# A four-block graph network: weights of the last residual split earlier, and the last attention taken apart differently

### What does this kernel compute?

```python
x = _layernorm(x + L0(x, edges), axis=-1)      # 3 message layers, 8-head attention
x = _layernorm(x + L1(x, src, dst), axis=-1)   # 12-head graph attention
x = _layernorm(x + L2(x, edges), axis=-1)      # two single-head convolutions, "c1" and "c2"
x = _layernorm(x + L3(x, edges), axis=-1)

def L3(x):
    h0 = x
    h = gat_conv(x, W1, heads=4, out=256)      # "g1"
    h = relu(layer_norm(h, g1, be1))
    h = h + (h0 @ Wr1 + br1)                   # "r1"
    h1 = h                                     # 128 x 1024
    h = gat_conv(h, W2, heads=1, out=768)      # "g2"
    h = layer_norm(h, g2, be2)
    return h + (h1 @ Wr2 + br2)                # "r2", the last residual
```

### Which lines change?

Units `U_R2 + 1` to `U_R2 + 3` of the last residual are copied and subtracted during c2 and just after it, two of the high parts into tiles that are free by then (`att_c1`, `pair`). The first unit of g2 is split before the maximum of the first pair of heads in g1, and in g1 the exponentials of the second pair go ahead of the copy of the first pair's transposed alpha. The bias rows of g1 move from among the residual products to the wait for x, where three of the warming products are left out; the transposes of x for g1 use other banks. In g2 the alpha is transposed after the first half of the residual, two products of the second half stand before the aggregation and the others, all with split weights, behind it; the two bias rows of the residual become one product over six partitions, which takes one more small transfer at the start. Epsilon is added to the first half's statistics instead of to the variance. x is added to the residual by VectorE before the aggregation is read.

```diff
-LATE = [*range(U_V, U_V + 3), *range(U_WO, U_WO + 3), *range(U_G1, U_R1), *range(U_G2, U_END)]
+LATE = [*range(U_V, U_V + 3), *range(U_WO, U_WO + 3), *range(U_G1, U_R1), *range(U_R2 + 1, U_END),
+        *range(U_G2, U_R2), U_R2]
...
+        def late_rounded(u, at, n):
+            if u in (U_R2 + 1, U_R2 + 2):
+                return (att_high if u == U_R2 + 1 else pair_high)[:, at:at + n]
+            return rounded(high_place(u) + at, n)
...
+                    g, at = ROW_AT["ln2b"]
+                    sp.dma_start(row3[ROW_BASE[g] + 3:ROW_BASE[g] + 6, ROW_AT["r2b"][1]:ROW_AT["r2b"][1] + D],
+                                 scratch[:, ROW_LEN[0] + at:ROW_LEN[0] + at + D]).then_inc(sem("rows_ready"), 16)
...
-            pe.wait_ge(sem("rows_ready"), 32)
+            pe.wait_ge(sem("rows_ready"), 48)
...
             def x_transposes(n):
-                keep_warm(G[0], W_BLOCK)
+                banks, filled = (G, A[2]) if n == 2 else (T, G[0])
+                if n == 2:
+                    first_rows(T, "g1b", 0, 512, stop=True)
+                keep_warm(filled, W_BLOCK - (3 if n == 2 else 0))
...
             pair_logits(1)
-            first_rows(T, "g1b", 0, 512, stop=True)
             residual([2])
...
-            second_residual(["high"])
+            second_residual(0, ["high"], range(6))
+            first_rows(A[0:2], "g2b", 0, HALF)
             logits(G[0], 1, "g2")
-            second_residual(["low"])
-            residual_rows(0)
-            pe.matmul(A[2][:, 0:HALF], ident[:, :], x[:, 0:HALF], start=False, stop=True).then_inc(sem("r2_proj"), 1)
+            second_residual(0, ["high"], range(6, K3))
+            second_residual(0, ["low"])
+            residual_rows(0).then_inc(sem("r2_proj"), 1)
             residual_rows(1)
-            first_rows(A[0:2], "g2b", 0, HALF)
             alpha_transposes(G[1], 1, "g2")
-            tail_products("high", range(3))
+            second_residual(1, ["high"], range(2))
             pe.wait_ge(sem("conv_alphaT"), CONV["g2"] + 1)
...
-            tail_products("high", range(3, K3))
-            tail_products("low features")
-            tail_products("low weights").then_inc(sem("r2_proj"), 1)
+            second_residual(1, ["high"], range(2, K3))
+            second_residual(1, ["low"]).then_inc(sem("r2_proj"), 1)
...
             late_high(U_G1 + 3)
+            late_high(U_R2 + 1)
             copy_h(A[2:4], HALF, 0, "c2")
             raw_logits(1, "c2")
             exponentials(1, "c2")
+            late_high(U_R2 + 2)
             copy_alphaT(1, "c2")
             copy_h(A[2:4], HALF, 1, "c2")
+            late_high(U_R2 + 3)
...
             copy_h(A[0:2], 512, 0, "g1")
+            late_high(U_G2)
             pair_raw(0)
             copy_h(A[0:2], 512, 1, "g1")
             pair_exponentials(0)
-            late_high(U_G2)
             pair_raw(1)
+            pair_exponentials(1)
             copy_pair_alphaT(0)
-            pair_exponentials(1)
             late_high(U_G2 + 1)
...
-            act.wait_ge(sem("r1_proj"), 2)
-            for u in range(U_R2, U_END):
-                late_high(u)
+            late_high(U_R2)
...
-            def row_variance():
-                step(v.bn_aggr(mv[:, :], stats[:, :]))
-                v.tensor_scalar(veps[:, :], mv[:, 1:2], EPS, None, ALU.add).then_inc(sem("ln_var"), 1)
+            def half_stats(half, src, n):
+                step(v.bn_stats(stats[:, 6 * half:6 * half + 6], src))
+                if half == 0:
+                    step(v.tensor_scalar(stats[:, 2:3], stats[:, 2:3], n * EPS, None, ALU.add))
+            def row_variance(n):
+                v.bn_aggr(mv[:, :], stats[:, :]).then_inc(sem("ln_var"), 1)
+                v.wait_ge(sem("ln_var"), n + 1)
...
-            attention(1, "c2", False, in_logits=(U_G1 + 3,))
+            attention(1, "c2", False, in_logits=(U_G1 + 3, U_R2 + 1))
+            late_low(U_R2 + 2)
             block_end(A[0:2], "c2_agg", LAYERS + 2)
...
+            late_low(U_R2 + 3)
...
             pair_diagonals(0)
+            late_low(U_G2)
             pair_maximum(0)
             terms_of(H3, "g1", 512, [1])
             pair_diagonals(1)
             pair_alpha(0)
             pair_maximum(1)
-            late_low(U_G2)
             pair_alpha(1)
...
             late_low(U_R2)
-            late_low(U_R2 + 1)
             terms_of(1, "g2", HALF)
...
-            attention(1, "g2", True, under_logits=lambda: tail_low(U_R2 + 2, 0, UNIT // 2))
-            tail_low(U_R2 + 2, UNIT // 2, UNIT)
-            tail_low(U_R2 + 3, 0, UNIT // 2)
-            tail_low(U_R2 + 3, UNIT // 2, UNIT)
+            attention(1, "g2", True)
+            v.wait_ge(sem("r2_proj"), 1)
+            step(v.tensor_tensor(x[:, 0:HALF], A[2][:, 0:HALF], x[:, 0:HALF], ALU.add))
...
-                v.wait_ge(sem("r2_proj"), half + 1)
+                step(v.scalar_tensor_tensor(x[:, s], norm[:, s], rstd[:, 0:1], x[:, s], ALU.mult, ALU.add))
                 if half == 1:
+                    v.wait_ge(sem("r2_proj"), 2)
                     step(v.tensor_tensor(x[:, s], A[3][:, 0:HALF], x[:, s], ALU.add))
-                step(v.scalar_tensor_tensor(x[:, s], norm[:, s], rstd[:, 0:1],
-                                            x[:, s] if half == 1 else A[2][:, 0:HALF], ALU.mult, ALU.add))
```

More of the change, by code:

```diff
@@ L67 @@
 POOL_LOWS = [U_G2 + 2, U_G2 + 3]
-TAIL_LOWS = [(U_R2 + 2, 0), (U_R2 + 2, UNIT // 2), (U_R2 + 3, 0), (U_R2 + 3, UNIT // 2)]
-LATE = [*range(U_V, U_V + 3), *range(U_WO, U_WO + 3), *range(U_G1, U_R1), *range(U_G2, U_END)]
+LATE = [*range(U_V, U_V + 3), *range(U_WO, U_WO + 3), *range(U_G1, U_R1), *range(U_R2 + 1, U_END),
+        *range(U_G2, U_R2), U_R2]
 def low_signal(u):
@@ L75, in low_signal @@
         return "pool_late_low", POOL_LOWS.index(u) + 1
-    assert u not in (U_R2 + 2, U_R2 + 3)
     return "late_low", [v for v in LATE if v not in POOL_LOWS].index(u) + 1
@@ L87, in high_place @@
         return (REGION + u - U_G1) * UNIT
-    if U_G2 <= u < U_END:
+    if U_G2 <= u < U_R2:
         return (u - U_G2) * UNIT
+    if u in (U_R2, U_R2 + 3):
+        return (RING - 1 if u == U_R2 else RING - 2) * UNIT
     return (REGION + u % REGION) * UNIT
@@ L183, in gnn_kernel @@
         h_nat = sb("h_nat", [P, D3])
-        pair = sb("pair", [P, 2, D])
+        pair, (pair_high,) = sb_under("pair", [P, 2, D], [("pair_high", [P, 2 * D], F32R)])
+        att_c1, (att_high,) = sb_under("att_c1", [P, 2 * D], [("att_high", [P, 2 * D], F32R)])
         agg_full = pair[:, 0, :].rearrange("p (k n) -> p k n", k=KC)
@@ L188, in gnn_kernel @@
         mv = sb("mv", [P, 2])
-        veps = sb("veps", [P, 1])
         mhalf = sb("mhalf", [P, 1])
@@ L237, in gnn_kernel @@
         V0 = 12 * P
-        att = {"c1": sb("att_c1", [P, 2 * D])[:, :], "c2": pair[:, :, :].rearrange("p a n -> p (a n)")[:, 0:2 * D],
+        att = {"c1": att_c1[:, :], "c2": pair[:, :, :].rearrange("p a n -> p (a n)")[:, 0:2 * D],
                "g1": part(V0, 2 * D3), "g2": part(V0 + 2 * D3, 2 * D)}
@@ L403, in reciprocal_deviation @@
                 pool.wait_ge(sem("ln_var"), n + 1)
-                pool.tensor_tensor(rstd[:, :], veps[:, :], mhalf[:, :], ALU.pow).then_inc(sem("ln_rstd"), 1)
+                pool.tensor_tensor(rstd[:, :], mv[:, 1:2], mhalf[:, :], ALU.pow).then_inc(sem("ln_rstd"), 1)
             def subtract_high(l, j):
@@ L422, in _ @@
                 pool.tensor_tensor(rounded(place(u), UNIT), ring[:, place(u):place(u) + UNIT],
-                                   rounded(high_place(u), UNIT).bitcast(F32), ALU.subtract
+                                   late_rounded(u, 0, UNIT).bitcast(F32), ALU.subtract
                                    ).then_inc(sem("pool_late_low"), 1)
@@ L489, in late_products @@
                         u = u0 + b // UNIT
-                        wh, wl = high_place(u) + b % UNIT, place(u) + b % UNIT
+                        wh, wl = late_rounded(u, b % UNIT, w), place(u) + b % UNIT
                         if ready is not None:
@@ L498, in late_products @@
                                 layer_unit(LAYERS, u % REGION)
-                            pe.matmul(bank_[:, 0:w], high[:, k, :], rounded(wh, w),
+                            pe.matmul(bank_[:, 0:w], high[:, k, :], wh,
                                       start=(k == 0 and not after_rows), stop=False)
@@ L502, in late_products @@
                         else:
-                            mm = pe.matmul(bank_[:, 0:w], low[:, k, :], rounded(wh, w), start=False,
+                            mm = pe.matmul(bank_[:, 0:w], low[:, k, :], wh, start=False,
                                            stop=(stop and k == chunks - 1))
@@ L768, in x_transposes @@
                         cc = half * HC + c
-                        mm = pe.transpose(T[half][:, c * P:(c + 1) * P], x[:, cc * P:(cc + 1) * P], ident[:, :])
+                        mm = pe.transpose(banks[half][:, c * P:(c + 1) * P], x[:, cc * P:(cc + 1) * P], ident[:, :])
```

(59 more changed lines are left out.)

### Where does the old version spend its time?

One profiled execution on the slowest core, in us unless ns is written; L12 is line 12 of the kernel. 1 busy time (PEld: TensorE's weight loads), 2 busy tenths in 40 slices (PEclk: granted clock), 3 DMA queues, 4 the chain that ended last, 5 costly groups with the idle time before them and its releaser, 6 DMA issues.

```text
span 255.6 us, 3564 instructions
## 1 busy us (share of the span) xinstructions
PE 237.8 (93%) x1318; PEld 189.9 (74%) x1328; DVE 201.6 (79%) x419; ACT 136.0 (53%) x206; POOL 35.5 (14%) x34
## 2 busy tenths in 40 slices
PE   7999989997999999999997999899999999999990
PEld 4587888787969996885884969675565578899770
DVE  0967999869986998799997788859842538979894
ACT  3155595767983799315563654972232215867100
POOL 4000000650065006500000000000000000092000
PEclk9999999999999999999997999999999999999997
DMA  7999999881988399999729545017063006600001
GB/s 266 405 342 363 421 412 408 332 341 33 383 339 297 104 364 422 412 404 386 324 92 420 231 150 222 0 56 296 0 246 124 0 3 235 258 3 0 1 0 62
DMA packets 12573, 58.52 MB, mean 229 GB/s; under 512 B 2630, under 2 KB 3078, under 8 KB 12422
## 3 DMA queue, kind: packets, MB, share of 16 engines
q1 hardware_dynamic: 12556, 58.30, 59.1%
HBM read 57.82 MB, written 0.47 MB: 228 GB/s over the span
## 4 chain that ended last, share of the span: by engine, by line
PE 58%; DVE 27%; issue 6%; ACT 5%; POOL 2%; POOLq 0%; DVEq 0%
PE bank L461 10%; PE bank L643 5%; PE bank L631 5%; PE bank L633 5%; DVE lows L1307 5%; PE bank L499 4%; DVE nodes L1454 3%; PE bank L501 3%; PE bank L434 3%; PE bank L503 3%; PE bank L891 3%; DVE highs L1486 3%; POOL rstd L404 2%; DVE norm L1365 2%; DVE lows L1486 1%
## 5 line engine op out<-in xcount | busy, mean ns | idle before, releaser
L1307 DVE TENSOR_TENSOR lows<-ring,highs 128x1536 fp32r<-128x1536 f32 x24 | 48.9, 2069 | 1.2 <-ACT highs L1015 1.1
L1015 ACT CAST highs<-ring 128x1536 fp32r<-128x1536 f32 x30 | 42.4, 1481 | 5.0 <-DMA ring<-in_stream 5.0
L631 PE MATMUL bank<-highs,act_parts 128*128 128x384 f32 x108 | 37.2, 345 | 2.4 <-DVE lows L1307 2.4
L633 PE MATMUL bank<-lows,act_parts 128*128 128x384 f32 x108 | 36.5, 338 | 0.0
L404 POOL TENSOR_TENSOR rstd<-veps,mhalf 128x1 f32<-128x1 f32 x9 | 4.9, 550 | 205.6 <-DVE veps L1357 205.6
L434 PE MATMUL bank<-warm 128*128 128x512 bf16 x86 | 24.3, 417 | 2.2 <-POOL warm L385 1.3
L461 PE MATMUL bank<-ring,actT 128*128 128x384 f32 x72 | 24.9, 497 | 0.0
L1078 ACT CAST lows<-ring 128x1536 fp32r<-128x1536 f32 x14 | 20.1, 1485 | 7.3 <-PE bank L503 5.3
L631 PEld LDWEIGHTS bank<-highs,act_parts 128*128 128x128 f32 x108 | 20.3, 188 | 3.7 <-DVE lows L1307 3.4
L410 POOL TENSOR_TENSOR lows<-ring,highs 128x1536 fp32r<-128x1536 f32 x6 | 20.8, 3472 | 10.4 <-DVE act_parts L1425 5.5
L461 PEld LDWEIGHTS bank<-ring,actT 128*128 128x128 f32 x72 | 13.8, 196 | 9.1 <-issue 1.1
(11 more groups left out here) (245 smaller groups left out, 463.4 us busy)
## 6 DMA issues: line engine op xcount, KB each, us to landing
ring<-in_stream SPq DMA_DIRECT2D x65, 768.0 KB, 7.1
ring<-in_edge SPq DMA_DIRECT2D x2, 768.0 KB, 8.2
region<-in_att SPq DMA_DIRECT2D x1, 1024.0 KB, 4.6
att_c<-in_att SPq DMA_DIRECT2D x1, 768.0 KB, 14.4
pair<-in_att SPq DMA_DIRECT2D x1, 768.0 KB, 9.1
region<-in_att SPq DMA_DIRECT2D x1, 768.0 KB, 6.5
ring<-in_edge SPq DMA_DIRECT2D x1, 640.0 KB, 10.8
x<-in_x SPq DMA_DIRECT2D x1, 384.0 KB, 3.1
```

The lines of the kernel that those rows point to most:

```text
L631: pe.matmul(bank_[:, 0:HALF], high, highs_r[:, b:b + HALF], start=False, stop=True, skip_group_check=True)
L633: mm = pe.matmul(bank_[:, 0:HALF], high, lows_r[:, b:b + HALF], start=False, stop=True, skip_group_check=True)
L1015: act.copy(highs_r[:, u], ring[:, u]).then_inc(sem("weight_high"), 1)
L1307: v.tensor_tensor(lows_r[:, u], ring[:, u], highs_r[:, u].bitcast(F32), ALU.subtract).then_inc(sem("weight_low"), 1)
```

### How long did it take before?

| what | value |
|---|---|
| measured time, median of 3 runs | 255.32 us (254.77 to 255.52) |
| profiled execution, its own time | 257.43 us |
| span of that execution in the trace | 255.6 us |
| TensorE busy | 237.8 us (93%) |
| VectorE busy | 201.6 us (79%) |
| ScalarE busy | 136.0 us (53%) |
| chain that ended last: TensorE, VectorE, issue, ScalarE | 58%, 27%, 6%, 5% |

### What was predicted before the run?

The prediction took VectorE and its list's order, not TensorE, to bound the end; 0.9 + 0.18 + 0.7 + 1.0 + 0.36 = 3.1 us, taken as 2.9 us, gave 252.4 us, range 251.3 to 254.0.

### What happened to the run time?

The edit saved 0.98% of the run time.

The kernel after takes 253.31 us (median of 20 runs, 252.24 to 254.86), the kernel before in the same sessions 255.93 us (20 runs, 254.77 to 258.61). The ratio is 0.9902, 95% interval 0.9876 to 0.9928: 2.5 us less, with an interval from 1.8 to 3.2 us. The forecast was 2.9 us. In both kernels ten of the 20 executions stand about 2 us above the other ten, in the kernel after mostly at a lower mean granted clock (0.985 to 0.988 against 0.991 to 0.995), and the kernels differ by 2.4 us in the lower half as in the upper.

What follows compares the result with a forecast made beforehand.

Steps and rivals of the forecast that it cites:

- sum of five terms: Whole kernel: 0.9 + 0.18 + 0.7 + 1.0 + 0.36 = 3.1 us saved, taken as 2.9 us for small waits.
- the epsilon step: Norms: 0.16 us leaves the chain between statistics and GpSimd, 0.18 us with its handover; 0.36 us in the layers.
- the last wait: End of the kernel: the second residual half, which VectorE waited for at 249.44 us, ends soon enough; no size given.
- Where the change acts, the end hangs on VectorE and not on TensorE: g1 and g2: VectorE and its list's order bound the end; low parts hold the chain 1.67 and 2.60 us in g2.
- The splits during the single-head convolutions cost nothing there: c2: units of about 1.7 us fit VectorE's idle 2.38 us before the maximum and 2.89 us before block end.
- Logits of the last convolution 0.7 us earlier: g2: terms start without the 1.67 us, but logits wait for six residual products and rows; about 0.7 us kept.
- about 1 us more between alpha and the statistics: g2, behind alpha: 2.60 us go, against one addition of x and the transposed alpha's way; about 1 us kept.
- The addition of x: g2, behind alpha: one addition of x was counted among the costs that leave about 1 us of 2.60 us.
- Second aggregation of the four-head convolution 0.9 us earlier: g1: second pair's exponentials start about 1 us earlier, bias rows leave TensorE's list there; second aggregation 0.9 us earlier.
- The forecast way to a slower kernel: c2: a late weight unit holds ScalarE's list; copies and block end wait about 3.5 us: 256.0 us; slower: 0.04.

### Why was the prediction right, and where its terms were off?

The kernel became 2.5 us faster (0.9902 of before, interval 0.9876 to 0.9928); 2.9 us were forecast as the sum of five terms.

**The main cause**, 1.6 of the 2.5 us, is that in the last convolution the lists of VectorE and of TensorE became shorter together. VectorE splits three of the four weight units of the last residual into high and low parts during the single-head convolutions and just behind them, where it was idle, instead of between the last convolution's projection and its norm. TensorE no longer adds x with a product of its own, as VectorE does that while it waits, and takes two products for the residual's bias rows instead of four. This part of the change alone shortened the last convolution from 22.83 to 21.54 us and the stretch from its norm to the last one from 4.88 to 4.57 us, where a wait for TensorE went (below), and left the single-head convolutions at 28.30 us. (A stretch goes from the start of GpSimd's power in one norm to that in the next.)

What the splits are worth without TensorE's shorter list was not measured. TensorE's timeline of the kernel before bounds it, here with that of the kernel with this part alone below it:

```profile
239.62 0.49 PE L844 MATMUL bank<-region,onesf 128*128 128x128 f32 x2 [0.23 <-DVE region L1598]
...
241.86 0.91 PE L987 MATMUL bank<-x,ident 128*128 128x384 f32 x2
242.70 0.82 PE L443 MATMUL bank<-row,ones 3*128 3x384 bf16 x4
...
244.15 1.55 PE L995 MATMUL bank<-h_nat,region 128*128 128x384 f32 x4
```

```profile
242.31 0.49 PE L977 MATMUL bank<-row,ones 6*128 6x384 bf16 x2
...
243.72 1.45 PE L992 MATMUL bank<-h_nat,region 128*128 128x384 f32 x4
```

VectorE's timeline with this part alone:

```profile
244.64 1.21 DVE L1353 BATCH_NORM_STATS2 stats<-bank 128x6 f32<-128x384 f32 x2 [1.37 <-PE bank L992]
...
249.26 0.56 DVE L1758 TENSOR_TENSOR x<-bank,x 128x384 f32<-128x384 f32 x1
```

The two halves' statistics of the last convolution in the chain of the kernel before:

```profile
245.24 0.47 DVE stats L1750
...
245.80 0.58 DVE stats L1750
```

Before, TensorE's list was as full as VectorE's. From the power before the convolution (224.05) to the end of the aggregation (245.70, the end of L995) TensorE waited once for another engine, 0.23 us, and the second half's statistics started 0.1 us behind that end, when VectorE had just come free. So the splits moved alone could have brought them forward by about 0.3 us, and TensorE's shorter list alone by less than 0.1 us, since VectorE reached the first half's statistics only at 245.24; both are estimates from these rows. With both, the way from the power to the end of the aggregation fell from 21.65 to 20.35 us (245.17 less 224.82), by as much as the stretch. With TensorE's old order put back in the changed kernel, where the x and bias products stay out of its list, 0.53 us of the gain went.

**Second cause:** the four-head convolution, 23.66 to 22.68 us when it is changed alone. The two parts add up: 1.57 and 0.96 us over the last four stretches, 2.53 us together, and 2.60 us with both in one kernel.

That 2.9 us came out so near to 2.5 is in part luck. Of the sum of 3.1 us, 0.54 us were the epsilon step's, which cost time instead, and 0.31 us came at the last wait, for which nothing was put down.

Point by point:

- *Where the change acts, the end hangs on VectorE and not on TensorE.* Half right. The chain before does pass through VectorE's splits, but TensorE's list lay close behind it: 0.23 us of waiting from the power before the last convolution to the end of its aggregation, and in the four-head convolution it was the chain as soon as ScalarE's list no longer was. Much of the gain came because the change also took products out of TensorE's list.
- *The splits during the single-head convolutions cost nothing there.* Right. VectorE's idle time before the maximum fell from 2.38 to 0.31 us and before the block end from 2.89 to 0.59 us, and both are still ended by another engine.
- *Logits of the last convolution 0.7 us earlier, about 1 us more between alpha and the statistics.* Near in size: 0.61 and 0.77 us in the kernel with this part alone. The addition of x, which was to cost part of the second, costs nothing, as VectorE then waits 1.37 us for the aggregation. The term was too large because that aggregation stands behind the transposed alpha's way through TensorE and ScalarE and two pairs of residual products; with three pairs there, and two more before the logits, the stretch was 0.53 us longer.
- *The last wait for TensorE was said to go, and nothing was put down for it.* It is worth 0.31 us (4.88 to 4.57 us): VectorE had waited 0.35 us there for the residual's second half. Two things took the wait away, and no run separates them. TensorE ends that half 2.33 us after the power instead of 2.45 (248.69 less 246.36, 249.33 less 246.88). And VectorE now normalises its second half first and adds the residual after that, so it reads the residual 2.90 us after the power (249.26 less 246.36) instead of 2.56 (249.44 less 246.88); in the old order about 0.2 us of waiting would be left, an estimate from these times.
- *Second aggregation of the four-head convolution 0.9 us earlier.* Right in size: the stretch is 0.98 us shorter when this part is changed alone. But the exponentials' order gives only part: with the lists of ScalarE and VectorE alone the stretch was 0.53 us shorter, and the other 0.45 us came when the two bias products left TensorE's list, which was then the chain.
- *The epsilon step leaves the chain and saves 0.18 us in the four-head convolution and 0.36 us in the layers.* This is the step that failed. With epsilon put back on the variance, the changed kernel's last four stretches were 77.07 us instead of 77.38, so by these two traces the step costs 0.31 us; the timings (0.9894 and 0.9902 of before) do not tell the two apart. The step does save 0.19 us between statistics and GpSimd (1.02 instead of 1.21 us from the start of the second half's statistics to the power), and the four-head stretch is 0.11 us shorter with it (22.57 against 22.68). But the normalising instruction then starts 0.10 us after the power's end instead of 0.03, since it stands behind two waits of which one has a place of its own in the queue (0.02 us, and 0.05 us to the start). In the last norm the step on the first half's statistics is on the chain, where VectorE goes from one half to the next without a pause (4.70 against 4.57 us); in the kernel before, where VectorE still waited there for TensorE, the same step put in alone saved 0.10 us over the four stretches. In the message layers it saves nothing either: from the first norm to the third it is 51.97 to 51.99 us in three kernels with the step and 51.89 to 51.92 us in four of the five without it (52.10 us in the fifth, the kernel before). The prediction had looked only at the instruction that goes away.

The Trainium skill's page "Perfetto Trace Analysis" (Identifying Dependency Chains) says that an instruction waiting on several engines may have extra semaphore instructions put in front of it. The trace agrees, with a queue entry of 0.02 us ahead of each normalisation in the changed kernel and none in the kernel with the old epsilon step; the price, 0.07 us, is from the trace.

The forecast way to a slower kernel, a weight unit that lands late and holds ScalarE, did begin: ScalarE waited 1.29 us for a unit. It then waited 1.33 us more for TensorE, so the list had that much to spare.

One piece stays open. With the epsilon step the last convolution is 0.22 us longer in the changed kernel (21.74 against 21.52 us), and the second wait explains 0.07 us of it. In the same stretch sixteen products take 2.83 us instead of 2.77 at a granted clock of 1.00; the cause was not found.

### What carries over to other kernels?

Work that has no reader yet belongs where its engine idles, even a whole stage earlier, if a free tile can hold the result: look for idle time that another engine ends, and check that it still does afterwards. When a wait is taken away, ask what the next list behind it is; in the four-head convolution nearly half of the gain came only when TensorE's list was shortened too, and in the last convolution two lists were full at once, so that neither could be shortened alone with much effect. And an instruction that is moved off one path must be priced at its new place and with the waits that it leaves behind: this one saved 0.19 us ahead of GpSimd's power and, by the traces, cost more than it saved.

### What did the runs show that was not expected?

A second wait in front of a VectorE instruction costs 0.07 us each time (0.10 against 0.03 us from the end of GpSimd's power to the normalisation), even though the semaphore of that wait had been met before the power began; it is so in all eight norms where the normalisation follows the power directly. And TensorE's granted clock fell to 0.50 in two of the profiled executions, for about three and six microseconds, in the same idle place where it stayed at 1.00 in other executions, those of two kernels with the very same code there included; the stretch around it took 54.24 and 55.76 us with the fall and 52.66 to 52.90 us without.
